# The first FFN chunk's preparation and layer 1's modulation rows, moved into the end of the first attention

**Trace summary.** The page is one execution under the profiler, slowest core; times in us unless marked ns, Lnnn a source line. Parts: engine busy times, 40 slices in busy tenths (PEclk is TensorE's granted clock), DMA queues, the critical chain, the costliest instruction groups (busy, mean ns, idle before and its releaser), DMA issues. The chain is left out here.

```text
span 750.1 us, 12256 instructions
## 1 busy us (share of the span) xinstructions
PE 705.2 (94%) x4315; PEld 607.7 (81%) x4315; DVE 550.5 (73%) x1233; ACT 442.1 (59%) x921; POOL 386.4 (52%) x421
## 2 busy tenths in 40 slices
PE   8969989999999999999998889999989999899997
PEld 5858878888888888888887779998867787677787
DVE  4567686768776777687676868999788887566666
ACT  3757656666676756666665544235488767545432
POOL 3876556545863477534662322412498445116773
PEclk9999999999999999999999999999999999999999
DMA  7000001000000000004001024000100000000001
GB/s 259 15 8 8 8 22 56 9 8 15 11 20 8 15 14 10 14 8 172 20 8 50 1 59 112 1 1 1 56 2 1 1 1 1 0 3 1 1 1 58
DMA packets 19131, 19.85 MB, mean 26 GB/s; under 512 B 2174, under 2 KB 17022, under 8 KB 19070
## 3 DMA queue, kind: packets, MB, share of 16 engines
q1 hardware_dynamic: 17950, 18.40, 7.7%
q10 hardware_dynamic: 1120, 0.66, 0.3%
HBM read 18.01 MB, written 1.05 MB: 25 GB/s over the span
## 5 line engine op out<-in xcount | busy, mean ns | idle before, releaser
L909 POOL TENSOR_TENSOR at_swapped<-at_swapped,at_sin 128x512 f32<-128x512 f32 x40 | 52.1, 1303 | 130.2 <-ACT at_swapped L588 130.2
L610 ACT ACTIVATE at_probs<-at_probs,at_negmax 128x128 f32<-128x128 f32 (+7 forms) x128 | 99.6, 778 | 31.8 <-DVE at_negmax L710 29.9
L710 DVE CUSTOM_DVE_ANT_0 at_probs<-at_scores,causal 128x128 f32<-128x128 f32 (+7 forms) x128 | 96.0, 750 | 17.4 <-PE at_scores L60 16.3
L501 PE MATMUL at_turn<-ident_sb,at_probs 128*128 128x128 f32 x576 | 85.0, 274 | 11.3 <-DVE at_full_T_lo L726 9.1
L501 PEld LDWEIGHTS at_turn<-ident_sb,at_probs 128*128 128x128 f32 x576 | 66.5, 140 | 19.8 <-issue 11.4
L603 ACT ACTIVATE at_edge_T_hi<-at_turn 128x128 fp32r<-128x128 f32 (+3 forms) x128 | 55.5, 434 | 33.4 <-PE at_turn L501 33.0
L58 PE MATMUL at_scores<-at_kT_hi,room 128*128 128x512 f32 (+1 forms) x192 | 66.3, 345 | 3.4 <-DVE at_negmax L710 3.4
L603 ACT ACTIVATE at_full_T_hi<-at_turn 128x512 fp32r<-128x512 f32 x64 | 38.2, 597 | 49.8 <-PE at_turn L501 47.6
L59 PE MATMUL at_scores<-at_kT_lo,room 128*128 128x512 f32 (+1 forms) x192 | 66.5, 347 | 0.0
L60 PE MATMUL at_scores<-at_kT_hi,room 128*128 128x512 f32 (+1 forms) x192 | 66.5, 346 | 0.0
L726 DVE TENSOR_TENSOR at_edge_T_lo<-at_turn,at_edge_T_hi 128x128 fp32r<-128x128 f32 (+3 forms) x128 | 61.3, 479 | 1.3 <-ACT at_edge_T_hi L603 0.8
(11 more groups left out here) (445 smaller groups left out, 2294.9 us busy)
## 6 DMA issues: line engine op xcount, KB each, us to landing
at_wq_in<-L_attn_Wqkv SPq DMA_DIRECT2D x16, 128.0 KB, 2.2
at_wo_in<-L_attn_Wo SPq DMA_DIRECT2D x16, 128.0 KB, 2.0
staging<-L_ffn_routed_w SPq DMA_DIRECT2D x7, 256.0 KB, 4.5
wmod<-L_wmod SPq DMA_DIRECT2D x2, 768.0 KB, 4.3
at_wmod<-L_wmod SPq DMA_DIRECT2D x1, 1024.0 KB, 9.0
staging<-L_ffn_w_gate SPq DMA_DIRECT2D x1, 1024.0 KB, 6.2
staging<-L_ffn_w_up SPq DMA_DIRECT2D x1, 1024.0 KB, 8.3
staging<-L_ffn_w_down SPq DMA_DIRECT2D x1, 1024.0 KB, 10.7
```

The lines of the kernel that those rows point to most:

```text
L501: mm = pe.transpose(p_turn[t % 2][:, b - b0, :], probs[:, s % 4, b * P:(b + 1) * P], m.ident[:, :])
L610: act.activation(row, row, ACT.Exp, scale=-1.0, bias=negmax[:, unit % 4:unit % 4 + 1], accum_out=rowsum[:, unit // NT % 2, i:i + 1])\
L710: dve.tensor_tensor_reduce(out=probs[:, s % 4, 0:width], in0=p_scores[s % 2][:, 0:width], in1=m.causal[:, S - width:], scale=-1.0, scalar= ...
L909: turning = pool.tensor_tensor(swapped[:, r % 2, :], swapped[:, r % 2, :], sin[:, cols], ALU.mult)
```

**Timings so far.**

| what | value |
|---|---|
| time, median of 3 runs (lowest to highest) | 753.32 us (751.27 to 753.81) |
| the profiled execution's own time | 751.87 us |
| span of that execution in the profile | 750.1 us |
| granted TensorE clock, mean | 0.995 of full speed |
| TensorE busy | 705.2 us, 94% |
| weight load of TensorE busy | 607.7 us, 81% |
| VectorE busy | 550.5 us, 73% |
| ScalarE busy | 442.1 us, 59% |
| GpSimd busy | 386.4 us, 52% |

**Reference program.**

```python
mod = (_silu(L0_c) @ L0_wmod).reshape(1, 6, 1, -1)
sa, ca, ga, sb, cb, gb = (mod[:, n] for n in range(6))
h = _layernorm(x) * (1 + ca) + sa
x = x + ga * attention0(h)          # 16 heads of 128, 4 key/value heads, rotary, causal
h = _layernorm(x) * (1 + cb) + sb
x = x + gb * ffn0(h)                # sparsify_2to4(silu(h @ w_gate) * (h @ w_up)) @ w_down
mod = (_silu(L1_c) @ L1_wmod).reshape(1, 6, 1, -1)
...                                 # attention1 and ffn1 (experts) in the same manner
```

**Modification.** Chunk 0 of the FFN (tiles 0 and 1) is normalised, turned, scaled and split inside the first attention's block, between the parts of its last head. Layer 1's shift and scale rows are made by TensorE just ahead of the last head's second half of `attend`, and its gate rows behind the last output products, in a PSUM bank that both blocks now share (`m.p_proj`); ScalarE loads its Silu table and reads the first rows there too. In the second block TensorE begins with the first gate product. The turn of chunk 1, its scaling and low half, the norm of tiles 4 to 7, the reading of the gates and GpSimd's roots of the last tiles are placed later. Left out of the diff are the lines that give both blocks the one bank.

```diff
@@ -144,6 +144,9 @@
                  for k, at in enumerate(((nc.sbuf_base + 31) // 32 * 32, MOD_TAIL))]
         m = Shared(x, ident, causal, modcol, gate, stats, meanvar, vareps, rstd, hT,
                    staging, staging1, staged, staged1, gate_w, expert_bias, gate_in, mod_row, tables, w2_gated, room, sqrt_in, sqrt_out, chain, nbias, csil, ones, staging_at, pool_chain, power, wmod1, mod_in, cwide, wide1)
+        m.normed, m.x_mm, m.h32_done, m.hx_hi, m.hx_ready = (sems("ffn_" + n) for n in ("normed", "x_mm", "h32_done", "hx_hi", "hx_ready"))
+        m.mod_mm, m.mod_read = sems("mod_mm"), sems("mod_read")
+        m.p_proj = top.enter_context(nc.psum_tensor("proj", [P, BANK], F32))
         attention0(nc, a, m, sems, sb, split)
         ffn0_attention1(nc, a, m, sems, sb, split)
         ffn1(nc, a, m, sems, sb, split)
...
@@ -292,6 +295,7 @@
         row_banks = score_banks[0:2] + turn_banks
         early_banks = [p_proj[:, :], p_att[:, :], turn_banks[0], turn_banks[1]]
         value_banks = score_banks + [p_proj[:, :], p_att[:, :]] * 2
+        p_first = turn_banks[0].rearrange("p (k t) -> p k t", k=KD)
         last_banks = [p_proj[:, :], p_scores[0][:, 0:BANK], p_scores[0][:, BANK:S], p_scores[1][:, 0:BANK]]
 
         def query_bank(c):
@@ -515,6 +519,13 @@
                         mm = product(pe, p_att[:, c0:BANK], v[g][:, t, :], turned_block(c, t), t == 0, t == last_tile)
                     if t1 == last_tile + 1:
                         mm.then_inc(att_mm, 1)
+
+                def mod_rows(bank, starts):
+
+                    for half, at in enumerate(starts):
+                        for k in range(KD):
+                            mm = pe.matmul(bank[:, half * DM:(half + 1) * DM], m.cwide[:, k, :], m.wmod1[k][:, at:at + DM], start=(k == 0), stop=(k == KD - 1))
+                    mm.then_inc(m.mod_mm, 1)
 
                 def slot(g, h, i):
                     head = g * PER_KV + h
@@ -572,9 +583,19 @@
                         pe.wait_ge(proj_free, len(uses))
                     out_job(H0 - 1, j, last_banks[j])
                 turn(KV0 * UNITS - 1)
+                pe.wait_ge(m.mod_in, 32)
+                pe.wait_ge(m.wide1, KD)
+                mod_rows(p_scores[1][:, BANK:S], (0, DM))
                 attend(H0 - 1, 1, 0, 8)
+                pe.wait_ge(m.normed, 2)
+                for k in range(KD):
+                    for n in range(2):
+                        mm = pe.transpose(p_first[:, k, n * P:(n + 1) * P], xn[:, n, k * P:(k + 1) * P], m.ident[:, :])
+                mm.then_inc(m.x_mm, 1)
                 for j in range(2, 4):
                     out_job(H0 - 1, j, last_banks[j])
+                pe.wait_ge(x_done, 1)
+                mod_rows(p_proj[:, :], (2 * DM, 5 * DM))
 
             @block.scalar
             def _(act):
@@ -682,8 +703,18 @@
                     slot(*here)
                 probs_hi(KV0 * UNITS - 2)
                 probs_hi(KV0 * UNITS - 1)
+                load_table(act, m, ACT.Silu, 0)
+                act.wait_ge(m.mod_mm, 1)
+                act.activation(m.mod_row[:, 0, :], p_scores[1][:, BANK:BANK + DM], ACT.Copy).then_inc(m.mod_read, 1)
+                act.activation(m.mod_row[:, 1, :], p_scores[1][:, BANK + DM:S], ACT.Identity, bias=1.0).then_inc(m.mod_read, 1)
                 attended_hi(H0 - 1, 1)
-                load_table(act, m, ACT.Silu, 0)
+                act.wait_ge(m.x_mm, 1)
+                for k in range(KD):
+                    ins = act.activation(h32[:, k, 0:2 * P], p_first[:, k, :], ACT.Identity,
+                                         scale=m.modcol[:, 0, 8 + k:9 + k], bias=m.modcol[:, 0, 6 + k:7 + k])
+                ins.then_inc(m.h32_done, 1)
+                act.wait_ge(m.h32_done, 1)
+                act.activation(m.hT.hi[:, :, 0:2 * P], h32[:, :, 0:2 * P], ACT.Copy).then_inc(m.hx_hi, 1)
 
             @block.vector
             def _(dve):
@@ -862,10 +893,16 @@
                 for n in FIRST_TILES:
                     dve.wait_ge(x_done, n // 2 + 1)
                     chain.step(dve.bn_stats(m.stats[:, n, :], m.x[:, n, :]))
+                variances(dve, m, chain, FIRST_TILES)
+                dve.wait_ge(m.sqrt_out, 3)
+                for n in range(2):
+                    dve.tensor_scalar(xn[:, n, :], m.x[:, n, :], m.meanvar[:, n, 0:1], m.rstd[:, n:n + 1],
+                                      ALU.subtract, ALU.mult).then_inc(m.normed, 1)
                 attended_lo(H0 - 1, 1)
-                variances(dve, m, chain, FIRST_TILES)
                 dve.wait_ge(inverted, H0 + 1)
                 last_add(2)
+                dve.wait_ge(m.hx_hi, 1)
+                dve.tensor_tensor(m.hT.lo[:, :, 0:2 * P], h32[:, :, 0:2 * P], as_f32(m.hT.hi[:, :, 0:2 * P]), ALU.subtract).then_inc(m.hx_ready, 1)
                 last_add(3)
 
             @block.gpsimd
...
@@ -1188,17 +1225,6 @@
                                            start=(half == 0 and e == 0), stop=(half == 1 and e == 3))
                     mm.then_inc(down_mm, 1)
 
-                def mod_rows(n):
-
-                    if n == 0:
-                        pe.wait_ge(m.mod_in, 32)
-                        pe.wait_ge(m.wide1, KD)
-                    for half in range(2):
-                        at = (2, 5)[half] * DM if n else half * DM
-                        for k in range(KD):
-                            mm = pe.matmul(p_y[n][:, half * DM:(half + 1) * DM], m.cwide[:, k, :], m.wmod1[k][:, at:at + DM], start=(k == 0), stop=(k == KD - 1))
-                    mm.then_inc(mod_mm, 1)
-
                 def mod_columns():
                     pe.wait_ge(mod_read, 2)
                     for j in range(6, 10):
@@ -1294,10 +1320,6 @@
                                          h == 0, h == 1)
                     mm.then_inc(out_mm, 1)
 
-                mod_rows(0)
-                turn_x(0)
-                turn_x(1)
-                mod_rows(1)
                 for u in range(UNITS):
                     c, half = divmod(u, 2)
                     if not half:
@@ -1306,6 +1328,7 @@
                     if u >= 2:
                         down(u - 2)
                     if u == 0:
+                        turn_x(1)
                         pe.wait_ge(wu_ready, KD)
                     wide(u, wu, p_up, mul_done, up_mm)
                     if u == 0:
@@ -1380,11 +1403,6 @@
                         act.wait_ge(compared, 3 * u)
                     act.activation(absh[:, :, :], h[u % 2][:, :, :], ACT.Abs).then_inc(abs_done, 1)
 
-                def read_rows():
-                    act.wait_ge(mod_mm, 1)
-                    act.activation(m.mod_row[:, 0, :], p_y[0][:, 0:DM], ACT.Copy).then_inc(mod_read, 1)
-                    act.activation(m.mod_row[:, 1, :], p_y[0][:, DM:], ACT.Identity, bias=1.0).then_inc(mod_read, 1)
-
                 def read_gates():
                     act.wait_ge(mod_mm, 2)
                     act.activation(m.gate[:, 1, :, :], p_y[1][:, :].rearrange("p (g d) -> p g d", d=DM), ACT.Copy).then_inc(mod_read, 1)
@@ -1469,13 +1487,11 @@
 
                 act.wait_ge(m.staged, 32)
                 weight_hi(0)
-                read_rows()
-                scale_shift(0)
                 weight_hi(1)
-                scale_shift(1)
-                read_gates()
                 for u in range(UNITS):
                     silu(u)
+                    if u == 0:
+                        scale_shift(1)
                     if u in (2, 4):
                         scale_shift(u // 2 + 1)
                     if u in (5, 7):
@@ -1485,6 +1501,7 @@
                         turned_hi(c)
                     magnitude(u)
                     if u == 0:
+                        read_gates()
                         read_columns()
                     if u == 1:
                         attention_weights_hi()
@@ -1653,18 +1670,13 @@
                         dve.wait_ge(proj_free, len(jobs) + 4 + n // 2 + 1)
                         chain.step(dve.bn_stats(m.stats[:, n, :], m.x[:, n, :]))
 
-                dve.wait_ge(m.sqrt_out, 3)
-                norm(FIRST_TILES)
-                for n in LAST_TILES:
-                    chain.step(dve.bn_stats(m.stats[:, n, :], m.x[:, n, :]))
-                low_x(0)
+                norm(range(2, 4))
                 for k in range(KD):
                     dve.wait_ge(wu_hi, k + 1)
                     dve.tensor_tensor(wu.lo[:, k, :], wu_in[:, k, :], as_f32(wu.hi[:, k, :]), ALU.subtract).then_inc(wu_ready, 1)
+                for n in LAST_TILES:
+                    chain.step(dve.bn_stats(m.stats[:, n, :], m.x[:, n, :]))
                 variances(dve, m, chain, LAST_TILES)
-                low_x(1)
-                dve.wait_ge(m.sqrt_out, 4)
-                norm(LAST_TILES)
                 dve.wait_ge(small_in, 32)
                 dve.tensor_tensor(norm_col[:, 2, :], norm_col[:, 0, :], norm_col[:, 1, :], ALU.mult).then_inc(col_ready, 1)
                 dve.wait_ge(m.gate_in, 32)
```

(19 more changed lines are left out.)

**After the run.** The edit hardly moved the run time (-0.34%).

| | before | after |
|---|---|---|
| time, median (lowest to highest), 8 runs each | 752.93 us (750.29 to 754.03) | 750.38 us (748.48 to 751.80) |
| ratio after / before, 95% interval | | 0.9966 (0.9951 to 0.9980) |
| span of the profiled execution | 750.1 us | 750.0 us |
| its own time | 751.87 us | 751.80 us |
| TensorE busy in it | 705.2 us | 705.3 us |

A forecast was written before the change was run, and what follows sets the result against it. The prediction took VectorE to bound the kernel at the seam and in every later unit; the second multiply's 4.4 us lead, kept to the end, made 753.3 minus 4.4, or 748.9 us, range 747.0 to 751.0.

The forecast's parts named there:

- The seam is about 1.0 us later: Between first attention and layer 0's FFN: gate rows (1.97 us at most) and a low half (about 0.7) delay it to 440.1.
- TensorE starts the gate product at once: At the FFN's start, TensorE begins the gate product immediately instead of 5.0 us after its own first instruction there.
- The forecast end of the up product: First FFN unit: gate and up take 2.9 us each, a turn between them 0.5, so up ends at about 446.5.
- The first multiply comes 6.0 us earlier: VectorE, first FFN unit: after some 6.5 us of norms and small work it multiplies at about 446.8 instead of 452.76.
- The second multiply comes 4.4 us earlier: VectorE, second FFN unit: it multiplies at about 455.5 instead of 459.97.
- The norm of the last four tiles costs VectorE 1.4 us behind the sparsify: After the first sparsify, VectorE pays 1.4 us for this norm at the undisturbed rate, not 3.03 beside GpSimd.
- the way in which the kernel ends slower: Seam slips 3 us, late norm takes 3.03 us and holds chunk 2's turn: about 756 us; chance of slower 0.04.
- Every later unit is VectorE's, so 4.4 us stay to the end: Rest of the FFN: VectorE sets each unit's cost, multiplies 7.21 us apart almost without pause, so the 4.4 us gain lasts.
- the likeliest case: Whole kernel: faster by over 0.3%, given a chance of 0.87.

**Why the prediction was right in direction and too large in size.**

The main cause of the measured gain, 2.5 us (ratio 0.9966, 0.9951 to 0.9980): TensorE's work behind the seam between the two blocks was moved into its own waits ahead of it, so that its unbroken run of FFN products begins 4.5 us sooner, counted from the last turn of the first attention. Before, TensorE made both pairs of modulation rows (1.9 us each) and the turns of chunks 0 and 1 between the seam and the first gate product, and had waited 1.57, 1.41 and 1.53 us in the last head and at the seam; now these rows and the turn of chunk 0 stand in those waits. 0.65 us of the 4.5 go to the turn of chunk 1, which now stands inside the run, and 1.9 go at the turn of chunk 2, 1.72 of it a plain stall for VectorE's norm of tiles 4 and 5. That leaves 1.9 us in the trace, inside the measured interval.

- *The seam is about 1.0 us later.* It is 0.65 us later. The low half and the gate rows at the end cost a little less than was feared. The first pair of rows and the turn of chunk 0 had no price in the sum; they fell into waits of 1.57 and 1.41 us, and the last half of `attend` starts 2.62 us after the last turn instead of 2.61.
- *TensorE starts the gate product at once.* It does, 0.33 us after its last product of the first attention's block. The forecast end of the up product, 446.5 us on the clock of the profile before, holds: the columns' product right behind it starts at 446.2 us on that clock, 3.9 us sooner.
- *The first multiply comes 6.0 us earlier.* 6.3 us.
- *The second multiply comes 4.4 us earlier.* 3.9 us. From the first multiply to the second 9.6 us passed where 8.7 were forecast. What is missing is in the compares of the first sparsify, 1.1 us: the prediction left them at 0.69 us each, but they now fall beside GpSimd's scaling of the down weights, and two of them take 1.22. With that scaling cut to one column each, all three took 0.69.
- *The norm of the last four tiles costs VectorE 1.4 us behind the sparsify.* 1.38 us. Its duration was right and its reader was overlooked: TensorE's next instruction, the turn of chunk 2, waits for it, 1.72 us. Of that, 1.1 us come from the slower compares ahead of the norm: with GpSimd's scaling cut, the wait was 0.61. The prediction named a held turn only as part of the way in which the kernel ends slower.
- *Every later unit is VectorE's, so 4.4 us stay to the end.* This is the step that failed. It took the interval of 7.21 us between the first two multiplies for the price of a unit. Those two units have no down product ahead of their up product. From the third on TensorE has one in each, eight pairs of float32 products 0.43 us apart, so that one down product begins 9.1 us after the other (461.47 to 470.60), and VectorE waits: 2.08 us ahead of the third multiply after the change. The lead of VectorE is 6.3, then 3.9, then 1.9 us at its first three multiplies, which is TensorE's lead. Two runs show which engine decides. With tiles 4 and 5 normed ahead of the first sparsify, the same instructions for VectorE in another order, VectorE's second multiply came 0.2 us sooner than in the changed kernel, TensorE's stall vanished and the kernel took 749.00 us against 750.99 of the changed kernel beside it; the trace has 1.96 us. With chunk 0's preparation alone moved, VectorE's first multiply was 3.0 us sooner than before and the kernel no faster: 754.36 us against 752.98, ratio 1.0011 (0.9992 to 1.0029).

The direction was reasoned: TensorE did start sooner, and the seam slipped little. That 750.4 us still lies in the range of 747.0 to 751.0 owes to the width of the range, not to this reasoning, which gave 748.9; and the likeliest case, faster by over 0.3%, came true by a hair at 0.34%, with an interval of 0.2 to 0.5%.

So the two parts of the change need each other. The preparation alone leaves 3.8 us of rows between the seam and the gate product. The rows alone leave TensorE without work while chunk 0 is made ready; it took 755.29 us, ratio 1.0030 (1.0016 to 1.0043), slower than before, because TensorE's clock was granted at 0.50 from about 443 us to 449.3 and the first unit's products took 8.52 instead of 5.81 us. These 2.7 us outweigh the 0.55 by which the gate product came sooner, and a wait of 0.61 us ahead of the turn of chunk 2 comes on top. The page "TensorE: Matmul & The Clock Gate" of the Trainium skill ("What's actually happening") says that the clock is gated to 1.2 GHz where the engine has not been busy; the trace agrees: in that run TensorE stood idle for 1.12 us, made 1.3 us of turns, and the clock fell in the idle 1.85 us behind them. Before the change, and with the rows put back at the seam, the granted clock there stayed at 1.00. By this comparison the modulation rows of the kernel before had a second use where they stood: they kept TensorE busy.

What stays open: the profiles of before and after differ by 2.6 us ahead of the change, and 2.5 of it is there at a copy of modulation columns that VectorE makes in both (20.77 us before, 23.30 after); from that copy to the last turn of the first attention both take 406.3 us. The six profiles of kernels with the changed kernel's code up to that turn have it between 426.75 and 429.63 us, the kernel before at 427.06, so the difference is laid to the execution and not to the change; it wasn't tested by itself.

**What to carry to other kernels.**

Price a pipeline's unit from one in its steady state, with every product in it. Where two engines are nearly full, look which of them never waits in that state: a lead of that engine lasts, while a lead of the other one turns into a wait. When an operation moves later, find the first instruction on the bounding engine that reads its result; here one norm behind a sparsify slowed by GpSimd cost 1.9 of the 3.9 us that the rest had won, and putting two tiles of it back ahead of the sparsify returned that. When work is taken off a seam where TensorE also waits, take the waits away too: here the clock fell in them.

**What the runs showed of the hardware that was not expected.**

- Two VectorE compares of 128x512 took 1.22 instead of 0.69 us beside GpSimd's scaling of the down weights. With GpSimd idle and the loads of layer 1's weights running on at 304 to 321 GB/s, all three took 0.69.
- Taking 3.8 us of TensorE's work off the seam, with chunk 0's preparation left there, was followed by a granted clock of 0.50 for some 6 us (two windows of 3 us each), and the kernel was 2.3 us slower than before. With the rows put back behind a wait of 2.13 us at the same seam, the gate products ran at the full clock.
